# Attention denominators of all 16 heads in one tensor, inverted once and spread by shuffles

**Profile.** One profiled execution on the slowest core, in us unless ns is written; L12 is line 12 of the kernel. 1 busy time (PEld: TensorE's weight loads), 2 busy tenths in 40 slices (PEclk: granted clock), 3 DMA queues, 4 the chain that ended last, 5 costly groups with the idle time before them and its releaser, 6 DMA issues.

```text
span 988.0 us, 18342 instructions
## 1 busy us (share of the span) xinstructions
PE 958.8 (97%) x6901; PEld 565.1 (57%) x6901; DVE 662.4 (67%) x1432; ACT 422.3 (43%) x835; POOL 100.2 (10%) x124
## 2 busy tenths in 40 slices
PE   8999889899999999999999999999999999999997
PEld 5777545565655656565564646464646464646544
DVE  6897878857568585766848485858585858575333
ACT  4677354353445354444433343434343333334232
POOL 0110110202020020201002020202020202000000
PEclk9999999999999999999999999999999999999999
DMA  7122020021210302121110303020202121111010
GB/s 239 48 64 85 12 76 23 1 86 23 86 22 20 86 0 85 21 64 22 31 46 12 81 6 83 11 74 15 69 26 59 35 50 42 22 42 22 1 22 22
DMA packets 16868, 45.29 MB, mean 46 GB/s; under 512 B 3520, under 2 KB 6336, under 8 KB 16832
## 3 DMA queue, kind: packets, MB, share of 16 engines
q1 hardware_dynamic: 14672, 36.95, 11.4%
q0 software_dynamic: 2160, 7.87, 5.0%
HBM read 28.56 MB, written 16.25 MB: 45 GB/s over the span
## 4 chain that ended last, share of the span: by engine, by line
PE 82%; DVE 11%; issue 4%; ACT 2%; DMA 1%; POOL 0%; DVEq 0%; ACTq 0%; SPq 0%; POOLq 0%
PE ffp L358 44%; PE wp L358 17%; PE yp L358 13%; PE yp L430 3%; DVE att L1073 2%; PE acc L399 2%; DVE att L1068 2%; PE wp L450 1%; DVE ln_stats L956 1%; PE wp L376 1%; DVE h_lo L951 1%; DMA xa<-x 1%; DVE att L1078 1%; ACT h_hi L761 1%; PE wp L430 1%
## 5 line engine op out<-in xcount | busy, mean ns | idle before, releaser
L358 PE MATMUL ffp<-h_hi,w 128*128 128x512 f16 x1024 | 388.8, 380 | 4.5 <-DVE h_lo L951 4.5
L358 PE MATMUL ffp<-h_lo,w 128*128 128x512 f16 x1024 | 388.1, 379 | 0.0
L951 DVE SCALAR_TENSOR_TENSOR h_lo<-ffp,h_hi 128x512 f16<-128x512 f32 x192 | 130.5, 683 | 209.4 <-ACT h_hi L761 209.4
L761 ACT ACTIVATE h_hi<-ffp 128x512 f16<-128x512 f32 x192 | 113.9, 593 | 275.7 <-PE ffp L358 275.6
L358 PEld LDWEIGHTS ffp<-h_hi,w 128*128 128x128 f16 x1024 | 100.1, 98 | 140.9 <-DVE h_lo L951 22.2
L358 PEld LDWEIGHTS ffp<-h_lo,w 128*128 128x128 f16 x1024 | 100.3, 98 | 111.0
L358 PE MATMUL yp<-w,h_hi 128*128 128x256 f16 x496 | 110.7, 273 | 0.0
L358 PE MATMUL yp<-w,h_lo 128*128 128x256 f16 x496 | 110.4, 273 | 0.0
L1073 DVE RECIPROCAL att<-att 128x512 f32<-128x512 f32 x32 | 107.2, 3351 | 0.4
L1410 POOL DMA_DIRECT2D out<-fo x15 | 13.4, 892 | 580.8 <-ACT fo L767 580.8
L745 ACT ACTIVATE v_f<-kv,pos_cols 128x264 f32<-128x264 f32 x128 | 56.4, 509 | 13.0 <-DVE kv L1008 12.0
(11 more groups left out here) (184 smaller groups left out, 1439.6 us busy)
## 6 DMA issues: line engine op xcount, KB each, us to landing
pos_rows<-pos_rows_in SPq DMA_DIRECT2D x16, 512.0 KB, 4.4
x1n<-x SPq DMA_DIRECT2D x16, 512.0 KB, 3.3
xa<-x SPq DMA_DIRECT2D x15, 512.0 KB, 3.3
out<-x1n SPq DMA_DIRECT2D x15, 512.0 KB, 5.0
out<-fo POOLq DMA_DIRECT2D x15, 512.0 KB, 5.3
h_hi<-k SPq DMA_DIRECT2D x2, 512.0 KB, 8.8
xa<-x SPq DMA_DIRECT2D x2, 256.0 KB, 2.9
qsc<-wkv_t SPq DMA_DIRECT2D x1, 512.0 KB, 4.6
```

What stands on the lines that cost most here:

```text
L358: return nc.tensor.matmul(dst, lhs, rhs, start=start, stop=stop)
L761: nc.scalar.activation(dst, hidden_bank(n)[:], ACT.Relu).then_inc(s_hh, 1)
L951: return nc.vector.scalar_tensor_tensor(out=dst, in0=src, scalar=scalar, in1=hi, op0=sign_op, op1=ALU.subtract)
```

**Old kernel.**

| | before |
|---|---|
| time, median of 3 (lowest to highest) | 987.55 us (985.89 to 988.36) |
| the profiled execution's own time / its span | 989.72 us / 988.0 us |
| PE busy | 958.8 us (97%) |
| VectorE (DVE) busy | 662.4 us (67%) |
| ScalarE (ACT) busy | 422.3 us (43%) |
| L1073, reciprocal 128x512, x32 | 107.2 us, 3351 ns each |
| L1068, denominators out of PSUM, 64x512, x64 | 684 to 694 ns each |
| L1078, quotient 128x512, x32 | 679 ns each |
| VectorE operations on 4 elements per partition (L962 to L983) | 0.16 to 0.18 us each |
| granted TensorE clock | 0.992 of full speed |

**Task.**

```python
q = relu(x @ Wq.T + bq); k = relu(x @ Wk.T + bk); v = x @ Wv.T + bv   # per head: L x 16
q_ = concat([q * sin, q * cos]); k_ = concat([k * sin, k * cos])      # L x 32
kv = einsum('nld,nlm->ndm', k_, v)
z = 1.0 / maximum(einsum('nld,nd->nl', q_, k_.sum(axis=1)), 1e-4)     # one number per row and head
attn = einsum('nld,ndm->nlm', q_, kv) * z[:, :, None]
out = attn @ Wo.T + bo
x = x + layernorm(out_of(layernorm(x)))
h = relu(s0 * (concat([x, -x]) @ w0)) * 2                              # 512 -> 1024, x here normed
h = relu(s1 * (h @ w1)) * 2                                            # 1024 -> 1024
x = x + layernorm(s2 * (h @ w2))                                       # 1024 -> 256
```

**Change tried.** Before, the matmuls with `kvd` put each denominator on all 16 partitions of its head, in two PSUM banks of 128 rows (eight heads each). VectorE took the maximum with 1e-4 out of both banks into `att`, inverted each half (2 x 128x512) and multiplied. Now each head's denominator stands on 8 rows only: of each 16 rows the first eight hold a head of the first bank, the other eight a head of the second, the rest of each bank being zero. Two operations take the first bank into `den`, two more take the maximum of the second bank with it, one reciprocal inverts all, a one-element memset waits for it, and two `stream_shuffle` operations spread the 8 rows of each head to 16 rows, one for each half of the heads. The first shuffle stands in the program where the first inversion ended, the second where the second inversion was.

```diff
--- before.py
+++ after.py
@@ -72,7 +72,10 @@
     cols = np.ascontiguousarray(by.transpose(2, 1, 3, 0)).reshape(P, NB * T * 2)
     ident = np.eye(P, dtype=np.float32)
     r, c = np.arange(P)[:, None] % PW, np.arange(PW)[None, :]
-    mask = (r // HD == c // HD).astype(np.float32)
+    mask = np.zeros((P, 1 + KE, PW), np.float32)
+    mask[:, 0] = r // HD == c // HD
+    for k in range(KE):
+        mask[:, 1 + k] = (c // HD == k) & (r // HD == c % HD // (HD // KE))
     return rows, cols, ident, mask
 
 
@@ -87,7 +90,7 @@
 
 
         ident = sb("ident", [P, P])
-        mask = sb("mask", [P, PW])
+        mask = sb("mask", [P, 1 + KE, PW])
         pos_cols = sb("pos_cols", [P, NB, T, 2])
         wq_hi = sb("wq_hi", [P, KE, E], F32R)
         wq_lo = sb("wq_lo", [P, KE, E], F32R)
@@ -125,6 +128,9 @@
         pos_rows = sb("pos_rows", [P, 2, CH])
         qsc = (sb("qsc0", [P, 2, KE, CH]), sb("qsc1", [P, 2, KE, CH]))
         att = sb("att", [P, KE, CH])
+        den = sb("den", [P, CH])
+        rec = sb("rec", [P, KE, CH])
+        table_v = sb("table_v", [P, 1])
         att_hi = sb("att_hi", [P, KE, CH], F32R)
         att_lo = sb("att_lo", [P, KE, CH], F32R)
         x1n = sb("x1n", [P, T, E])
@@ -229,6 +235,7 @@
         s_atp = sem("att_in_psum")
         s_den = sem("den_ready")
         s_rden = sem("rden_ready")
+        s_rec = sem("rden_spread")
         s_att = sem("att_ready")
         s_ath = sem("att_hi_ready")
         s_atl = sem("att_lo_ready")
@@ -540,7 +547,7 @@
             close_acc()
 
             spare = [wp[0], wp[1], acc[0], acc[1]]
-            pe.wait_ge(s_kvt, 1 * 3)
+            pe.wait_ge(s_kvt, 1 * 4)
             scaled(0)
             attend(0, ffp)
             pe.wait_ge(s_xtl, (NB + 1) * KE)
@@ -695,7 +702,7 @@
             with pe.Fori(1, NB - 3) as f:
                 both(f, False)
             both(NB - 3, True)
-            pe.wait_ge(s_kvt, 2 * 3)
+            pe.wait_ge(s_kvt, 2 * 4)
             with pe.Fori(NB - 2, NCH - 2) as f:
                 ff_at(f)
             ff_at(NCH - 2, False)
@@ -1042,13 +1049,11 @@
                     sums = acc[h][:, 0:2 * VW].rearrange("p (s c) -> p s c", s=2)
                     nc.vector.tensor_copy(k_sum[:, h, :, :], sums[:, :, PW:VW]).then_inc(s_sum, 1)
                     nc.vector.tensor_tensor(kvn[:, h, :, :], sums[:, :, 0:PW],
-                                            mask[:].rearrange("p (o c) -> p o c", o=1).to_broadcast([P, 2, PW]),
-                                            ALU.mult).then_inc(s_kvt, 1)
+                                            mask[:, 0:1, :].to_broadcast([P, 2, PW]), ALU.mult).then_inc(s_kvt, 1)
                 dve.wait_ge(s_sum, (b + 1) * KE)
-                nc.vector.tensor_tensor(kvd[:].rearrange("p h s c -> p (h s) c"),
-                                        mask[:].rearrange("p (o c) -> p o c", o=1).to_broadcast([P, 2 * KE, PW]),
-                                        k_sum[:].rearrange("p h s o -> p (h s) o").to_broadcast([P, 2 * KE, PW]),
-                                        ALU.mult).then_inc(s_kvt, 1)
+                for h in range(KE):
+                    nc.vector.tensor_tensor(kvd[:, h, :, :], mask[:, 1 + h:2 + h, :].to_broadcast([P, 2, PW]),
+                                            k_sum[:, h, :, :].to_broadcast([P, 2, PW]), ALU.mult).then_inc(s_kvt, 1)
 
             def q_cos(c, pos):
 
@@ -1062,20 +1067,30 @@
             def denominators(c, dens=wp):
 
                 dve.wait_ge(s_atp, c + 1)
-                for k in range(KE):
-                    for r0 in (0, P // 2):
-                        r1 = P // 2 - r0
-                        nc.vector.tensor_scalar(att[r0:r0 + P // 2, k, :], dens[k][r1:r1 + P // 2, :], EPS_DEN, None,
-                                                ALU.max).then_inc(s_den, 1)
+                for r0 in (0, P // 2):
+                    r1 = P // 2 - r0
+                    nc.vector.tensor_scalar(den[r0:r0 + P // 2, :], dens[0][r1:r1 + P // 2, :], EPS_DEN, None,
+                                            ALU.max).then_inc(s_den, 1)
+                for j, r0 in enumerate((0, P // 2)):
+                    r1 = P // 2 - r0
+                    dve.wait_ge(s_den, c * G + j + 1)
+                    nc.vector.scalar_tensor_tensor(out=den[r0:r0 + P // 2, :], in0=dens[1][r1:r1 + P // 2, :],
+                                                   scalar=EPS_DEN, in1=den[r0:r0 + P // 2, :],
+                                                   op0=ALU.max, op1=ALU.max).then_inc(s_den, 1)
 
             def invert(c, k):
-                dve.wait_ge(s_den, c * G + 2 * k + 2)
-                nc.vector.reciprocal(att[:, k, :], att[:, k, :]).then_inc(s_rden, 1)
+                if k == 0:
+                    dve.wait_ge(s_den, c * G + G)
+                    nc.vector.reciprocal(den[:], den[:]).then_inc(s_rden, 1)
+                    dve.wait_ge(s_rden, c + 1)
+                    nc.vector.memset(table_v[:], 0.0)
+                nc.vector.stream_shuffle(rec[:, k, :], den[:], [k * HD + r // HD * (HD // KE) for r in range(PW)]
+                                         ).then_inc(s_rec, 1)
 
             def quotients(c, k):
 
-                dve.wait_ge(s_rden, c * KE + k + 1)
-                nc.vector.tensor_tensor(att[:, k, :], yp[k][:], att[:, k, :], ALU.mult).then_inc(s_att, 1)
+                dve.wait_ge(s_rec, c * KE + k + 1)
+                nc.vector.tensor_tensor(att[:, k, :], yp[k][:], rec[:, k, :], ALU.mult).then_inc(s_att, 1)
 
             def split_att(c, k):
                 dve.wait_ge(s_ath, c * KE + k + 1)
```

**Forecast.** The prediction took TensorE, busy 97% of the span, to bound the kernel. Its terms summed as 987.5 + 7.5 (passes 6 to 13) - 3.5 (start-up) = 991.5 us, with a range of 986.5 to 995.5 us.

**Effect.** The kernel needs nearly the same time, 0.43% more.

| | before | after |
|---|---|---|
| time, median of 10 runs each (lowest to highest) | 987.3 us (985.89 to 989.85) | 991.99 us (990.62 to 992.89) |
| ratio after to before, 95% interval | | 1.0043 [1.0033, 1.0053] |
| the profiled execution's own time / its span | 989.72 / 988.0 us | 991.5 / 989.8 us |

The two profiled executions lie only 1.8 us apart, where the medians lie 4.7 us apart.

The account below looks back on a forecast made before the run.

Parts of the forecast that it names:

- the sum: Whole kernel: 987.5 us before, plus 7.5 us in eight passes, minus 3.5 us at the loop's beginning, gives 991.5 us.
- VectorE's work would fall by 29 us: All 16 chunks: one 3.35 us reciprocal less, two shuffles and a memset more, about 1.8 us less each, 29 us in all.
- the passes with projections: Passes 1 to 5: projections lie between the hidden groups, so neither the added nor the removed work reaches TensorE: 0.
- the delay: Passes 6 to 13: work added ahead of h_lo of group 10 has no slack, so each pass grows about 0.9 us.
- the piece: Ahead of h_lo of group 10: shuffle 0.68 us, memset with waits, last denominator's latency (0.2 to 0.3); +7.5 us over eight passes.
- the start-up: Chunks 0 and 2: each gives back a 3.26 us reciprocal less two shuffles and the memset, 1.8 us: -3.5 us together.

**Why the sum came out, and why two of its terms were too large.**

**The main cause.** In eight passes of the loop, one shuffle of 128x512 and a one-element memset with its wait were put into the chain of work that TensorE waits for; the reciprocal that they replaced stood behind that stretch, where nobody waited for it. Each of these passes grew from 48.67 to 49.43 us, 8 x 0.76 = 6.1 us. With this shuffle and the memset left out from chunk 3 on, the pass fell to 48.64 us and the kernel from 992.0 to 985.5 us. With all instructions kept, but shuffles and quotients moved behind the point that TensorE waits for, the pass fell to 48.04 us and the kernel to 980.7 us.

**That VectorE's work would fall by 29 us, mostly beside a busy TensorE, and the passes with projections would not change: right.** VectorE's busy time fell by 28.3 us, and the kernel went from 987.3 to 991.99 us. The passes with projections took 58.41 us before and 58.39 us after.

**That the delay would pass in full to TensorE in passes 6 to 13: right.** The delay of `h_lo` of group 10 appears as a wait of 0.66 us at group 12, while the old wait of 0.56 us at group 13 stays. With the shuffle moved just behind group 10 the kernel took 991.91 us, and the two waits had become one of 1.35 us at group 13. So the limit is the whole stretch from the attention matmuls to `h_lo` of group 11, through the quotient and the layer-norm statistics. The prediction left out its last leg, which runs through ScalarE: ScalarE waits 1.43 us for the variance, and its `h_hi` of group 11 stands behind the standard deviation. That changed nothing in the sum, since the leg is the same before and after.

**That the piece would cost 0.94 us a pass, 7.5 us in all: too much.** It cost 0.75 us by VectorE's rows and 0.76 us by the pass, 6.1 us in all. I had priced the shuffle by its full length, like the quotient; it lasts 0.72 us, but the next instruction starts 0.62 us after it, since VectorE's instructions overlap at their ends. I had added a latency for waiting on the last denominator: the time from the first denominator to the reciprocal stayed 2.88 us. And the memset runs beside the shuffle; with its wait it adds 0.13 us. The Trainium skill, on the page "VectorE: DVE Perf Modes", section "The perf-mode tier table", gives about 2400 ns for a shuffle of 2048 elements, from which 600 ns is an estimate for 512. The trace agrees in the spacing (0.61 to 0.62 us from its start to that of the next instruction that does not wait for it), while the instruction itself lasts 0.72 us.

**That the start-up would give back 1.8 us each for chunks 0 and 2, 3.5 us in all: right in place and sign, too large.** The traces show 2.8 us. For chunk 0 the time from the first reciprocal to the matmul that ends TensorE's long idle stretch fell from 23.8 to 22.4 us: the reciprocal of 3.26 us that went had covered a ScalarE copy of 0.64 us, which the chain now passes through. For chunk 2 the time from its first reciprocal to the next eight transposes on TensorE, which wait for VectorE, fell from 27.57 to 26.16 us; it is 27.57 us in all three traces with the old start-up and 26.16 or 26.17 us in all four with the new one. By the medians the gain is smaller: with VectorE's old work put back for the first three chunks alone the kernel took 993.79 us, which is 1.8 us more than the changed kernel, or 1.5 us by the ratios.

What stands between 2.8 and 1.8 us is not shown run by run, but the traces show what moves times by such amounts. In the start-up the granted clock falls to half speed (0.50, 1.2 instead of 2.4 GHz) behind stretches in which TensorE stood idle, but not each time: it fell after 2.82 us of idle time in the kernel before, and at the same place, after 2.92 us, it did not in the changed kernel. In the stretch from the reciprocal of chunk 2 to that of chunk 3 one such fall more made the difference between 61.33 and 62.90 us. From the first reciprocal to that of chunk 3, executions with the new start-up took 124.36, 125.80, 124.12 and 124.38 us, those with the old one 128.56, 126.96 and 125.62 us. The Trainium skill, on the page "TensorE: Matmul & The Clock Gate", Part 1, says of the slow phase at a kernel's start that its extent varies from run to run of one kernel. In these traces the later falls vary in the same way, as the seven times just given show.

The first error made the forecast too long by 1.4 us, the second too short by 0.7 us by the traces, 1.7 us by the medians. That the sum came within 0.5 us of the measured time is therefore in part luck; that the passes would lose more than the start-up gives back is not.

**What to carry to other kernels.**

Before cheapening an operation, find the exact wait of the bottleneck engine that the stretch around it ends in, and ask on which side of that point the saved and the added pieces stand: 28 us less work on VectorE cost 4.7 us here, and the same instructions behind that point made it 0.7% faster than the kernel before (980.7 us, ratio 0.9929). A wait removed at one step can return at the next, as here (0.66 us gone at one group, 0.56 us grown to 1.35 us at the next), so measure the period of a pass, not the single wait. Price an added instruction by the spacing of the instructions around it, and where a long instruction goes away, look for what it had been covering.

**What the hardware showed beyond this.**

- A memset of one element per partition behind a reciprocal and ahead of a shuffle costs little: it starts 0.02 us after the shuffle and lasts 0.06 us, within the shuffle's time, and the mask load ahead of the shuffle takes 0.01 us. With the wait for the reciprocal's end the shuffle starts 3.40 us after the reciprocal, where `h_lo` had followed after 3.27 us.
- A single profiled execution can mislead on a change of half a per cent: the profiled ones were 1.8 us apart, the medians 4.7 us. The period of the passes did not vary: 48.67 us in both profiles of the kernel before, 49.43 us in that of the changed kernel and in the one with the old start-up. What varied was the start-up.
